# Front of a transformer block on one core: weights split by quarters, bounded exponents, attention output kept by quarters of tokens

## The diff under test

- The exponent of 1/scale is bounded by log(1e10) before the exponential, where before it was bounded by 30 and the result clipped to 1e10 by eight operations of VectorE; those are gone.
- Wr, Wv and Wk are split by quarters of 128 output features (12 + 12 operations in place of 3 on ScalarE, 8 on GpSimd and 4 on VectorE), with a semaphore each for the high and low parts of a matrix; the order of these on the three engines is new. Ln is ahead of them on ScalarE.
- The first four tiles go through four places of SBUF and four PSUM banks; VectorE normalises all four before it makes a low part. Tile 6 is normalised ahead of step 0.
- TensorE transposes the identity into a free bank 37 times around the first four tiles' transposes. Step 0 waits for the four high parts only, and takes the products hi·hi, lo·hi (low part of the weights), hi·lo.
- The attention's output is kept as four quarters of 256 tokens, each with its high and low part, and pair 2's gate matrices load after output tiles 2 and 4 of the second sequence, its up matrices after tile 6, the first down matrix after tile 8, and the second one later, where both stood.

The diff, cut to its core:

```diff
+MOST = math.log(1e10)
...
-        out_hi, out_lo = (tile(f"out_{n}", [P, KC, T], F32R, at=out_at + i * 4 * K4) for i, n in enumerate(("hi", "lo")))
+        out_parts = tile("out_parts", [P, 4, 2, KC, 2 * P], F32R, at=out_at)
+        def out_half(side, c, h):
+            return out_parts[:, 2 * h:2 * h + 2, side, c, :]
+        def out_tile(side, c, i):
+            return out_parts[:, i // 2, side, c, i % 2 * P:(i % 2 + 1) * P]
+        def by_quarter(ap):
+            return ap.rearrange("p (q t) -> p q t", q=2)
...
+        def outputs(i, c):
+            return raw[i][:, :, c * P:(c + 1) * P]
+        def x_bank(n):
+            return (ps_t[0], ps_t[1], ps_k[1], ps_v[1])[n] if n < 4 else ps_t[n % 2 if n < TILES else 1]
+        def xn_place(n):
+            return xw_ring[n - 2] if n in (2, 3) else xn[n % 2]
...
@@ sync
+            sp.wait_ge(y_ready, TILES + 2)
+            fill_matrix(sp, 2, 0, (0,))
+            sp.wait_ge(y_ready, TILES + 4)
+            fill_matrix(sp, 2, 0, (1,))
+            sp.wait_ge(y_ready, TILES + 6)
+            fill_matrix(sp, 2, 1)
             sp.wait_ge(y_ready, 2 * TILES)
-            for k in range(2):
-                load_matrix(2, k)
+            fill_matrix(sp, 2, 2, (0,))
             sp.wait_ge(row_ready, SEQS)
...
-            load_matrix(2, 2)
+            fill_matrix(sp, 2, 2, (1,))
@@ gpsimd
             powers(3)
-            for i in (0, 2):
-                for c in range(KC):
-                    if c == 0:
-                        pool.wait_ge(hi_ready, i + 1)
-                    ins = pool.tensor_tensor(w_lo[i][:, :, c, :], split(raw[i], c), w_hi[i][:, :, c, :].bitcast(F32), ALU.subtract)
-                ins.then_inc(lo_ready, 1)
-            powers(2)
+            def low(i, c):
+                pool.wait_ge(hi_ready[i], c + 1)
+                pool.tensor_tensor(w_lo[i][:, c, :, :], outputs(i, c), w_hi[i][:, c, :, :].bitcast(F32),
+                                   ALU.subtract).then_inc(lo_ready[i], 1)
+            pool.wait_ge(xn_ready, 4)
+            low(0, 0)
+            low(0, 1)
+            low(2, 0)
+            low(2, 1)
+            low(0, 2)
+            low(2, 2)
+            powers(1)
+            low(0, 3)
+            powers(1)
+            low(2, 3)
+            powers(1)
@@ scalar
+            act.wait_ge(setup, 2)
+            act.activation(dec[:, 3, :], dec[:, 2, :], ACT.Ln).then_inc(setup, 1)
             turned_x(0)
+            high(0, 0)
             turned_x(1)
-            high(0)
             turned_x(2)
             turned_x(3)
-            high(1)
-            high(2)
-            act.wait_ge(setup, 2)
-            act.activation(dec[:, 3, :], dec[:, 2, :], ACT.Ln).then_inc(setup, 1)
+            high(1, 0)
+            high(0, 1)
+            high(2, 0)
+            high(1, 1)
+            high(2, 1)
+            for c in range(2, KC):
+                for i in range(3):
+                    high(i, c)
@@ vector
-            def invert(s):
-                c, h = s % KC, s // KC
-                t = slice(h * HALF, (h + 1) * HALF)
-                dve.tensor_scalar(inv[:, c, t], inv[:, c, t], 1e10, None, ALU.min).then_inc(inv_ready, 1)
...
             for n in range(1, 4):
                 x_stats(n)
                 x_norm(n - 1)
-                ...
-                else:
-                    x_low(n - 2)
-                if n == 3:
-                    x_norm(3)
-            x_low(2)
-            x_low(3)
-            dve.wait_ge(hi_ready, 2)
+            x_norm(3)
+            for n in range(4):
+                x_low(n)
             for c in range(KC):
-                ins = dve.tensor_tensor(w_lo[1][:, :, c, :], split(raw[1], c), w_hi[1][:, :, c, :].bitcast(F32), ALU.subtract)
-            ins.then_inc(v_lo_ready, 1)
+                dve.wait_ge(hi_ready[1], c + 1)
+                dve.tensor_tensor(w_lo[1][:, c, :, :], outputs(1, c), w_hi[1][:, c, :, :].bitcast(F32),
+                                  ALU.subtract).then_inc(lo_ready[1], 1)
...
-                dve.tensor_scalar(inv[:, c, :], pos_i[:, :], dec[:, 4, c:c + 1], 30.0,
+                dve.tensor_scalar(inv[:, c, :], pos_i[:, :], dec[:, 4, c:c + 1], MOST,
                                   ALU.mult, ALU.min).then_inc(power_ready, 1)
@@ tensor
-                if s % STEPS in (0, KC):
+                if s == 0:
+                    pe.wait_ge(xhi_ready, TILES // 2)
+                elif s % STEPS in (0, KC):
                     pe.wait_ge(xlo_ready, s // STEPS * TILES + (h + 1) * TILES // 2)
...
-                        parts = parts[0::3] + parts[1::3] + parts[2::3]
+                        parts = parts[0::3] + parts[2::3] + parts[1::3]
                     for n, (w, xp) in enumerate(parts):
+                        if s == 0 and n == KC:
+                            pe.wait_ge(lo_ready[i], 1)
                         if s == 0 and n == 2 * KC:
-                            pe.wait_ge((lo_ready, v_lo_ready, lo_ready)[i], (1, 1, 2)[i])
+                            pe.wait_ge(xlo_ready, TILES // 2)
...
+            def keep_busy(count):
+                for _ in range(count):
+                    pe.transpose(ps_r[1][:, 0:P], ident[:, :], ident[:, :])
             pe.wait_ge(ident_steps, 2)
-            for n in range(4):
-                turn_x(n)
+            keep_busy(14)
+            turn_x(0)
+            keep_busy(9)
+            turn_x(1)
+            keep_busy(8)
+            turn_x(2)
+            keep_busy(2)
+            turn_x(3)
+            keep_busy(4)
```

More of the change, by code:

```diff
@@ L20 @@
+import math
 from contextlib import ExitStack
@@ L300, in moe_block @@
         power_ready, inv_made = sem("power_ready"), sem("inv_made")
-        hi_ready, lo_ready = sem("hi_ready"), sem("lo_ready")
-        v_lo_ready = sem("v_lo_ready")
+        hi_ready, lo_ready = ([sem(f"{n}_ready_{m}") for m in "rvk"] for n in ("hi", "lo"))
         wo_hi_ready, wo_lo_ready = sem("wo_hi_ready"), sem("wo_lo_ready")
@@ L310, in moe_block @@
         xhi_ready, xlo_ready = sem("xhi_ready"), sem("xlo_ready")
-        inv_ready = sem("inv_ready")
         r_ready, k_ready, v_ready = sem("r_ready"), sem("k_ready"), sem("v_ready")
@@ L372, in tile_part @@
             return x[h][:, :, i * P:(i + 1) * P]
-        def split(ap, k):
-            return ap[:, k, :].rearrange("p (c m) -> p c m", m=P)
+        def outputs(i, c):
[4 more added lines that the diff above has]
+            return xw_ring[n - 2] if n in (2, 3) else xn[n % 2]
         def turned_after(s):
@@ L552, in scale_step @@
                 if b == 0:
-                    pool.wait_ge(inv_ready, s + 1)
+                    pool.wait_ge(inv_made, c + 1)
                 pool.tensor_tensor(v_sb[u][:, :], v_sb[u][:, :], inv[:, c, t], ALU.mult).then_inc(vscaled, 1)
@@ L560, in out_low @@
                 u, c, h = s % 2, s % KC, s % STEPS // KC
-                t = slice(h * HALF, (h + 1) * HALF)
                 pool.wait_ge(outhi_done, s + 1)
-                pool.tensor_tensor(out_lo[:, c, t], r_sb[u][:, :], out_hi[:, c, t].bitcast(F32),
+                pool.tensor_tensor(out_half(1, c, h), by_quarter(r_sb[u][:, :]), out_half(0, c, h).bitcast(F32),
                                    ALU.subtract).then_inc(outlo_done, 1)
@@ L601, in _ @@
                 scale_step(s)
-                if s < 2:
+                if s == 0:
                     powers(1)
@@ L697, in turned_x @@
             def turned_x(n):
-                bank_n = n % 2 if n < TILES else 1
                 act.wait_ge(xn_turned, n + 1)
@@ L701, in turned_x @@
                     act.wait_ge(k_ready, STEPS)
-                act.activation(tile_part(x_hi, n), ps_t[bank_n][:, :].rearrange("p (c t) -> p c t", c=KC),
+                act.activation(tile_part(x_hi, n), x_bank(n)[:, :].rearrange("p (c t) -> p c t", c=KC),
                                ACT.Copy).then_inc(xhi_ready, 1)
@@ L726, in out_high @@
                 if s == 0:
-                    act.wait_ge(lo_ready, 2)
-                    act.wait_ge(v_lo_ready, 1)
+                    for i in range(3):
+                        act.wait_ge(lo_ready[i], KC)
                 if s == STEPS:
                     act.wait_ge(y_ready, TILES)
-                act.activation(out_hi[:, c, h * HALF:(h + 1) * HALF], r_sb[u][:, :], ACT.Copy).then_inc(outhi_done, 1)
+                act.activation(out_half(0, c, h), by_quarter(r_sb[u][:, :]), ACT.Copy).then_inc(outhi_done, 1)
             def norm_x(n, m):
@@ L797, in output_weights @@
                 act.wait_ge(rows_ready, 1)
-                act.activation(row_w[:, :], ps_v[1][:, :], ACT.Copy).then_inc(rows_copied, 1)
+                act.activation(row_w[:, :], ps_t[1][:, :], ACT.Copy).then_inc(rows_copied, 1)
                 act.wait_ge(rows_ready, 2)
@@ L810, in _, with high @@
             act.activation(dec[:, 1, :], dec[:, 0, :], ACT.Sigmoid).then_inc(setup, 1)
-            def high(n):
-                act.wait_ge(raw_in[n], 16)
```

(84 more changed lines are left out.)

## What the kernel has to compute

```python
# attention, on h = layernorm(x)
r = sigmoid(h @ Wr.T);  k = h @ Wk.T;  v = h @ Wv.T
log_decay = log(clip(sigmoid(decay), 1e-7, None))
scale = exp(pos[:, None] * log_decay[None, :])
scaled = k * v / clip(scale, 1e-10, None)
out = r * (cumsum(scaled, axis=1) * scale)
normed = (out - mean(out)) * rsqrt(var(out) + 1e-5) * gn_weight + gn_bias   # over a whole sequence
x = x + normed @ Wo.T
# experts, on h = layernorm(x): top 4 of 64 by router logits, at most 64 tokens each,
# y = (silu(h @ w_gate[e]) * (h @ w_up[e])) @ w_down[e], weighted and added; and a shared expert for all
```

## Where the time went without the edit

| what | value |
|---|---|
| time, median of 3 runs | 696.11 us (696.05 to 696.33) |
| the profiled execution's own time | 696.56 us |
| its span in the trace | 694.7 us |
| TensorE matmul busy (PE) | 658.8 us, 95% of the span |
| VectorE (DVE) / GpSimd (POOL) / ScalarE (ACT) busy | 316.5 / 219.8 / 162.8 us |
| DMA, mean over the span | 203.95 MB, 294 GB/s |
| TensorE busy in 0 to 10 / 10 to 20 / 20 to 30 us | 2.23 / 7.46 / 10.00 us |
| DMA share in 215 to 225 / 225 to 235 / 235 to 245 / 245 to 255 us | 0.42 / 0.80 / 1.03 / 0.71 |

### Its profile

One profiled execution on the slowest core, in us unless ns is written; L12 is line 12 of the kernel. 1 busy time (PEld: TensorE's weight loads), 2 busy tenths in 40 slices (PEclk: granted clock), 3 DMA queues, 4 the chain that ended last, 5 costly groups with the idle time before them and its releaser, 6 DMA issues. The chain is left out here.

```text
span 694.7 us, 8795 instructions
## 1 busy us (share of the span) xinstructions
PE 658.8 (95%) x3165; PEld 389.7 (56%) x3165; DVE 316.5 (46%) x750; ACT 162.8 (23%) x268; POOL 219.8 (32%) x210
## 2 busy tenths in 40 slices
PE   4999999999999898999999999999999999999982
PEld 2687878878878753444454454445444444444430
DVE  5887567849958682222233222323323323232321
ACT  5923114633211411211111111112112111111210
POOL 5537446535558222021221220203220122212112
PEclk9999999999999999999999999999999999999997
DMA  8201005722875988999999999999999999999973
GB/s 321 81 7 55 1 31 191 266 74 79 314 265 205 347 325 326 402 405 404 391 399 400 363 399 386 403 369 388 387 405 385 370 385 388 402 396 366 394 225 44
DMA packets 53628, 203.95 MB, mean 294 GB/s; under 512 B 7878, under 2 KB 8262, under 8 KB 53201
## 3 DMA queue, kind: packets, MB, share of 16 engines
q1 hardware_dynamic: 37504, 170.06, 61.3%
q0 software_dynamic: 9072, 21.52, 13.0%
q10 hardware_dynamic: 7008, 11.80, 4.5%
HBM read 179.48 MB, written 24.13 MB: 293 GB/s over the span
## 5 line engine op out<-in xcount | busy, mean ns | idle before, releaser
L657 POOL DMA_INDIRECT out_dram<-ym,midx x32 | 51.3, 1604 | 282.2 <-DVE ym L1266 130.4
L1613 PE MATMUL bank<-w_sb,xT 128*64 128x384 f32 x768 | 129.1, 489 | 0.8 <-ACT xT L884 0.8
L1398 PE MATMUL bank<-x_hi,w_parts 128*128 128x512 f32 x368 | 115.3, 396 | 2.2 <-DVE x_lo L997 2.2
L1613 PEld LDWEIGHTS bank<-w_sb,xT 128*64 128x64 f32 x768 | 53.0, 137 | 71.0 <-issue 67.8
L1398 PEld LDWEIGHTS bank<-x_hi,w_parts 128*128 128x128 f32 x368 | 70.0, 191 | 18.0 <-DVE x_lo L997 3.0
L1398 PE MATMUL bank<-x_lo,w_parts 128*128 128x512 f32 x184 | 71.0, 395 | 0.0
L1201 DVE TENSOR_TENSOR sg<-sg,bank 128x384 f32<-128x384 f32 x32 | 17.8, 555 | 116.6 <-PE bank L1613 62.6
L1531 PE MATMUL bank<-sh_sb,xS 128*128 128x384 f32 x208 | 69.2, 486 | 0.0
L1634 PE MATMUL bank<-w_sb,guT 128*64 128x512 f32 x288 | 65.9, 592 | 2.8 <-DVE ym L1266 2.8
L1531 PEld LDWEIGHTS bank<-sh_sb,xS 128*128 128x128 f32 x208 | 38.7, 191 | 24.1
L911 ACT ACTIVATE y<-bank,wcol 128x512 fp32r<-128x512 f32 x26 | 17.9, 687 | 121.3 <-PE bank L1634 121.3
(11 more groups left out here) (189 smaller groups left out, 939.1 us busy)
## 6 DMA issues: line engine op xcount, KB each, us to landing
w_sb<-in_L_ffn_w_down SPq DMA_DIRECT2D x48, 768.0 KB, 21.1
w_sb<-in_L_ffn_w_gate SPq DMA_DIRECT2D x48, 768.0 KB, 16.6
w_sb<-in_L_ffn_w_up SPq DMA_DIRECT2D x48, 768.0 KB, 19.5
extra<-in_L_ffn_w_gate SPq DMA_DIRECT2D x16, 768.0 KB, 20.1
extra<-in_L_ffn_w_up SPq DMA_DIRECT2D x16, 768.0 KB, 19.9
extra<-in_L_ffn_w_down SPq DMA_DIRECT2D x16, 768.0 KB, 22.7
ring<-in_L_attn_x SPq DMA_DIRECT2D x14, 256.0 KB, 3.7
xS<-xt_dram SPq DMA_DIRECT2D x13, 256.0 KB, 18.2
```

The costliest lines, as they stand in the source:

```text
L657: pool.indirect_dma_start(out=out[:, :], out_offset=bass.IndirectOffsetOnAxis(ap=midx[j % 3][u][:, :], axis=0), in_=ym[u][:, :], in_offset ...
L1398: ins = pe.matmul(ps[u][:, :], w, xp, start=(n == 0), stop=(n == len(parts) - 1))
L1613: ins = pe.matmul(ps[e * C:(e + 1) * C, 0:I], xT[:, c, e * C:(e + 1) * C], gate_up(2 * j + u, e, k)[:, c, :], start=(c == 0), stop=(c == K ...
```

## Expected

The prediction took TensorE to bound the time where the change acts, with the DMA engines full beside it in the expert stage. It summed 696.1 - 4.4 (front) - 1.0 (routing) = 690.7 us, range 687.3 to 694.0 us.

## On the chip

The kernel needs nearly the same time, 0.18% less.

The changed kernel takes 694.92 us (median), the kernel before 696.09 us in the same comparison: a ratio of 0.9982, with a 95% interval of 0.9975 to 0.9988. That is 1.2 us less, where 5.4 us less had been forecast. One of the changed kernel's 16 executions took 2,398.88 us, and the ratio leaves it out; the other 15 took 693.38 to 698.06 us. The profiled execution took 693.99 us, with a span of 692.2 us; it is one of the shorter ones (the spans before and after differ by 2.5 us), so its stages are read against each other, and times are compared by medians.

The account below looks back on a forecast made before the run.

Parts of the forecast that it names:

- the front: Stages up to the first projection matmuls: 4.4 us gained, from an earlier projection start and a faster first eight matmuls.
- the start of the projection: First projection matmul: about 12.1 us instead of 14.72, with the fourth tile normalised at 10.1 instead of 11.58; 2.6 us gained.
- the step that the fillers make the first eight projection matmuls run at the later rate: Start of projection: filler transposes bring 2.07 and 1.91 us per four matmuls to 1.07 each; 1.8 us gained.
- the way to a slower kernel: Steps 1 to 3 each wait 2 us for GpSimd's low quarters, residual stores 1 us later: 697.7 us; slower, chance 0.07.
- All later stages should just shift: Stages after the front: they keep their durations and start sooner, so the gains ahead reach the end; no size of its own.
- The eight clips taken from VectorE: Bounded exponent removes eight VectorE clips; counted as nothing, since VectorE does not set the pace afterwards.
- The routing term: Routing: token-list transfers find a shorter queue, and the first down product's 2.8 us wait may shrink; 1.0 us counted.
- TensorE bounds the time: Where the change acts: TensorE hardly waits from 14.72 us on and is busy 200.00 of 200.00 us in the expert stage.
- the earlier landing: Pair 2's weights landing sooner: worth nothing itself, since TensorE does not wait for weights in the expert stage.

## Review

### Why the prediction was wrong

The main cause of the small outcome (1.2 us less, where 5.4 had been forecast): the 3.28 us that the front gained were given back between 37 and 51 us, where TensorE waits for VectorE. VectorE's work up to the transpose of tile 7 sets that point. Three other orders of the same work left the start of step 3 at 50.5 to 51.3 us; with VectorE's low parts of Wo made two steps later it started at 48.24 us instead of 50.95, and the kernel took 690.79 us.

**What held.** The front was to gain 4.4 us and gained 3.28: 0.94 us in the start of the projection (2.6 forecast), and (25.39 - 14.72) - (22.11 - 13.78) = 2.34 us in step 0 behind it. For the step that the fillers make the first eight projection matmuls run at the later rate, 1.8 us were forecast from 2.07 + 1.91 us. These two rows overlap by 0.20 us; the eight went from 3.78 us to 2.14, 1.64 us less, and the rest of step 0 became faster too. The step held. TensorE also waited for none of GpSimd's quarters, the cost that was named as the way to a slower kernel. After the change the four transposes of a tile take 1.13 us at 6.92 us and 0.64 us at 11.74 us, behind the fillers, though the granted clock is written as 1.00 (2.4 GHz) in both stretches. The Trainium skill, TensorE: Matmul & The Clock Gate, Part 1, says that the engine starts throttled and that activity releases it; the durations agree, the clock column here does not show it. That the fillers are what raised the rate is argued from these rows; a kernel without them was not run.

**The start of the first projection.** Forecast was 12.1 us, and it was 13.78. The fourth tile was normalised at 10.23 us, nearly as estimated, but the fillers stand in the same queue as the transposes, and they still ran slowly. Tile 1 was ready at 8.33 us (7.79 + 0.54), and its transposes ran from 9.76 us, behind nine fillers. In the kernel with two of GpSimd's quarters moved, which is the same up to there, the same fillers took about half as long in the profiled execution. First the changed kernel, then that one:

```profile
7.84 2.13 PE L1503 MATMUL bank<-ident 128*128 128x128 f32 x9
9.76 1.06 PE L1369 MATMUL bank<-ident,xn 128*128 128x128 f32 x4
```

```profile
7.53 1.15 PE L1501 MATMUL bank<-ident 128*128 128x128 f32 x9
8.51 0.64 PE L1367 MATMUL bank<-ident,xn 128*128 128x128 f32 x4
...
12.29 2.11 PE L1430 MATMUL bank<-x_hi,w_parts 128*128 128x512 f32 x8 [0.25 <-ACT x_hi L734]
```

There the projection started at 12.29 us, and at 12.02 us in the kernel with tile 6's normalisation put back: close to the forecast. So the prediction left out what the fillers cost as long as they run at the slower rate. Why that rate ended sooner in two of the profiled executions stays open.

**The step that failed.** "All later stages should just shift", because VectorE "does not set the pace afterwards". In the kernel before, TensorE had waited only 0.20 us for VectorE ahead of step 3, and that was read as room. It was a tie: VectorE was 9.06 us busy of 10 in 40 to 50 us (in the second row, the number behind TensorE's 10.00 and its weight loads' 8.29).

```profile
50.44 0.75 PE L1341 MATMUL bank<-ident,xn 128*128 128x128 f32 x4 [0.20 <-DVE xn L981]
```

```profile
40.00:50.00 10.00, 10.00 (x49) 8.29 (x47) 9.06 (x15) 1.09 (x2) 2.62 (x6) 1.00 0.00 1
```

Once TensorE came 3.28 us sooner, it waited 0.98 and 2.30 us. VectorE also got later. It now normalises three tiles ahead of step 0 instead of two; the three take 1.41 to 1.44 us each, where the two took 0.55, since they are released together with GpSimd products; and the first product kv of step 0 starts at 34.57 us instead of 33.01.

Putting GpSimd's products elsewhere (695.09 us), putting the tile's normalisation back (694.74 us) and both (694.70 us) left step 3's start within 50.5 to 51.3 us. In the first two of these profiled executions step 0 ended at 20.59 and 20.31 us, 4.8 and 5.1 us sooner than in the kernel before and more than the 4.4 us forecast, and of that 0.45 and 0.14 us were left at step 3. In the two kernels with the tile put back a part of the loss is the granted clock, which fell behind TensorE's wait. But VectorE had tile 7 normalised only at 49.64 and 50.04 us there, and in the kernel before step 3 followed that point by 0.55 us; an estimate from these rows is that step 3 could not have started before 50.2 and 50.6 us at the higher level either.

Nor could VectorE start much sooner. With the tile put back it was idle ahead of step 0's first product until GpSimd's scaled v was there, which needs ScalarE's copy of v:

```profile
32.43 0.69 DVE L1043 TENSOR_TENSOR kv<-bank,v_sb 128x512 f32<-128x512 f32 x1 [1.84 <-POOL v_sb L589]
```

ScalarE makes that copy behind its exponentials, at 30.33 us in that kernel and at 30.27 us in the kernel before, so the front's lead does not reach it. From the start of this product to the end of tile 7's normalisation VectorE takes 17.2 us there, 17.2 us with GpSimd's quarters moved as well, and 17.4 us in the kernel before.

Taking the low parts of Wo out of VectorE's steps 1 and 2 (4.2 us, 2.47 of them ahead of tile 7's transpose) brought step 3 to 48.24 us and the time to 690.79 us. Of these 4.1 us, TensorE's lead at the first expert matmul is 2.54 us. Where the rest comes from stays open; the two profiled executions differ by only 2.4 us of span.

VectorE had set the pace a little later as well. From step 3 to the output projection TensorE gained 1.07 us, and in the kernel before it had waited 0.77 us for a low part of VectorE at 60.16 us, a wait that is gone. The eight clips taken from VectorE had been counted as nothing. The wait is gone too where tile 6's normalisation is put back, so that tile's place is not the reason; a kernel with the clips left in was not run.

**The routing term.** 1.0 us was counted for a shorter wait of "the first down product". That wait stands in the last group, and was read from a total without its place in time. The token list did land in 1.7 us instead of 6.2, but the first expert matmul gained only 0.24 us beyond the 1.07 us of the stages ahead, and with pair 2's loads put back, all else as changed, it came no later (263.99 us instead of 264.25). Still, the early loads are worth about 0.7 us: put back, the kernel took 695.60 us instead of 694.92, a ratio of 0.9999 (0.9990 to 1.0008) to the kernel before, though TensorE's first expert matmul was 1.57 us ahead of that kernel's. That the term's size came near is luck.

**What bounds the end.** "TensorE bounds the time" missed that the last 40 us are a chain of additions into the output, each waiting for the one ahead and each slower beside the weight traffic: 7.7 to 8.2 us while weights move, 4.5 to 4.9 us after, before and after the change. Two of the changed kernel's chain, start and time to landing:

```profile
661.67 7.74 DMA out_dram<-ym,midx
...
670.30 4.86 DMA out_dram<-ym,midx
```

With most of the last pair's weights left out (and the Wo parts late in both), the kernel took 686.65 us instead of 690.79. The last pair's first matmul moved by 0.56 us only; its down product, which had waited 1.57 us for ym, the buffer that the additions read, came 2.30 us sooner. The Trainium skill, DMA: Bandwidth & Descriptors, section "Issuing engines are not separate DMA queues", says that transfers of all issuing engines end up on the same 16 DMA engines; the longer additions agree. Loading pair 2 early pays although no matmul waits for it. The traces with early and late loads show why in part: the weight traffic ends some 2 us sooner with the early ones, and the last down product waits 1.6 us instead of 2.1. So the earlier landing, which the prediction counted as worth nothing, was a good part of what was measured.

### What to carry to other kernels

Before a stage is fed sooner, look at how long the engine behind it has waited, and for whom: an engine that is 90% busy and has just been in time is a second bound, and a gain ahead of it stops there. Where reordering does not move such a point, take work out of the stretch ahead of it. A wait read from a total needs its place in time before it goes into a sum.

### What the runs showed of the hardware

- A normalisation of VectorE (128x512 f32, SBUF to SBUF) takes 0.55 us alone and 1.41 to 1.44 us when a GpSimd product of two SBUF operands starts just ahead of it, and it then ends 0.28 us after GpSimd's (26.72 + 1.27 = 27.99 against 26.86 + 1.41 = 28.27 us). The Trainium skill, SBUF — State Buffer, section "Who interferes with whom", says that the two share a pair of ports that one holds for a whole instruction; these ends agree. A product of VectorE on two SBUF operands took 0.69 us alone and 1.77 us beside a GpSimd product.
- VectorE's four exponent operations (128x1024, int32 to f32) took 2.74 us together with no GpSimd product beside them, and 3.73, 4.73 and 5.77 us with one, two and three products (128x512 f32) beside them, in the kernel with tile 6's normalisation put back, the changed kernel, the one with two quarters moved and the one with both moves.
- After a wait of TensorE of 3.17 us, in the kernel with tile 6's normalisation put back, the granted clock was 0.57 over the following 4 us, and step 2 took 50.41 - 40.65 = 9.76 us, against 47.85 - 39.56 = 8.29 us behind a wait of 1.03 us with the Wo parts late. The wait's length alone does not tell whether the clock falls: after 1.76 us, with both moves, it was 0.50 from 42 to 44 us; after 2.30 us, in the changed kernel, it was 1.00 from 50 to 58 us.
